# A pre-norm layer on eight cores: a new table of places for the attention's pieces, the sigmoid on ScalarE, W_o in eight loads, the scale diagonals on GpSimd

### Which function is being tuned?

```python
# x: (16, 2048, 1024); _silu, reshapes and casts cut
def attn(x):                       # x already normed
    delta = sigmoid(x @ W_t.T + b_t) * 0.99 + 0.01
    Bu    = x @ W_b.T + b_b        # 16 states
    A_exp = exp(A * delta)
    h     = scan(h = A_exp * h + Bu, along the sequence)
    y     = h @ W_c.T + b_c + x * D
    return y @ W_o.T + b_o

def bitlinear(x, w):               # ternary weights, one scale for each row of w
    scale = clip(mean(abs(w), axis=1), 1e-5)
    return x @ (clip(round(w / scale), -1, 1) * scale).T

def ffn(x):                        # hidden size 4096
    h = bitlinear(x, w_fc) + gate * (x @ v.T @ fast_b.T @ u.T)
    return bitlinear(relu(h) ** 2, w_proj)

x = x + attn(layernorm(x))
x = x + ffn(layernorm(x))
```

### Which lines change?

Each engine's pieces of the attention get new places, 0 to 43 instead of 0 to 33. Tile 0 and tile 1 take three places in two steps, later tiles one place in a unit. On ScalarE and VectorE the attention's piece of a unit comes before the `relu` or `square` of that unit in tiles 1 to 7. The sigmoid is exp(-ln(1 + exp(-z))) on ScalarE in place of an add and a reciprocal on VectorE. W_o is loaded in eight parts behind units 11 to 18 in place of one load behind unit 10. The 32 diagonals are made on GpSimd.

```diff
-LAG = 7
-LEAD0 = 22
+LAG = 6
+LEAD0 = 23
...
-    def first_pos(u):
-        return u + 4 if u < 12 else u - 1 if u >= 17 else -1
-    def place(i, unit_no):
-        return unit_no - LEAD0 if i == 0 else unit_no
+    def three_in_two(k):
+        return range(max(3 * k // 2, 0), max(3 * (k + 1) // 2, 0))
+    def at_step(u):
+        if u < 9:
+            return three_in_two(u + 4)
+        return three_in_two(u - 3) if u >= 16 else range(0)
+    def at_chunk(i, unit_no):
+        return three_in_two(unit_no - LEAD0) if i == 0 else range(unit_no, unit_no + 1)
...
     # SyncE: the four x blocks come first (two of them stood behind unit 3)
-        sy.dma_start(out=wo_s[:], in_=woT.rearrange("(c p) m -> p c m", p=P)).then_inc(d_wo, 16)
...
         for u in range(11, NU):
             load_unit(u)
+            if u < 11 + DCH:
+                sy.dma_start(out=wo_s[:, u - 11], in_=woT[P * (u - 11):P * (u - 11) + P, :]
+                             ).then_inc(d_wo, 16)
...
     # GpSimd, behind spill(1), the stores of the second group
-        load_x(1)
+        for c in range(NFC):
+            g.wait_ge(v_sc, DCH + c + 1)
+            if c >= 2:
+                g.wait_ge(p_wt, NPJ + 2 * (c - 1))
+            g.tensor_scalar(out=dg[:, c % 2], in0=ident[:], scalar1=sfc[:, c % 2:c % 2 + 1],
+                            scalar2=None, op0=ALU.mult).then_inc(g_dg, 1)
+            if c == 12 or c == 14:
+                load_x(c // 2 - 2)
+        load_x(6)
+        load_x(7)
...
     # ScalarE
         def scan_in(g):
...
+            sc.wait_ge(a_q, 3 * g + 1)
+            sc.activation(out=e1[:], in_=e1[:], func=AF.Ln, bias=1.0).then_inc(a_q, 1)
         def decay(g):
-            sc.wait_ge(v_q, g + 1)
+            sc.wait_ge(a_q, 3 * g + 2)
+            sc.activation(out=e1[:], in_=e1[:], func=AF.Exp, scale=-1.0).then_inc(a_q, 1)
+            sc.wait_ge(a_q, 3 * g + 3)
...
     # ScalarE (VectorE likewise, with square)
                 for unit_no in range(2 * HCH):
+                    if i + 1 < NT:
+                        attention(at_chunk(i, unit_no), i + 1)
                     if unit_no < HCH:
                         relu(i, unit_no)
-                    if i + 1 < NT:
-                        attention(place(i, unit_no), i + 1)
...
     # VectorE: sigmoid(g) (add 1, reciprocal) and the diagonal in ternary(u) go
```

More of the change, by code:

```diff
@@ L196, in build_nc @@
     d_y = [sem(f"d_y{i}") for i in range(NXF)]
-    g_ms, g_id, g_v, g_gt = sem("g_ms"), sem("g_id"), sem("g_v"), sem("g_gt")
+    g_ms, g_id, g_v, g_gt, g_dg = (sem("g_ms"), sem("g_id"), sem("g_v"), sem("g_gt"),
+                                   sem("g_dg"))
     p_gt, p_woc, p_t1, p_b, p_y, p_wt = (sem("p_gt"), sem("p_woc"), sem("p_t1"),
@@ L205, in build_nc @@
                                           sem("a_e1"), sem("a_z"), sem("a_xp"))
+    a_q = sem("a_q")
     a_ln2, a_r2, a_n2, a_we, a_relu = (sem("a_ln2"), sem("a_r2"), sem("a_n2"),
@@ L210, in build_nc @@
                                            sem("v_wb"), sem("v_woc"))
-    v_bn1, v_s1, v_n1, v_q1, v_q, v_h0, v_h = (sem("v_bn1"), sem("v_s1"), sem("v_n1"),
-                                               sem("v_q1"), sem("v_q"), sem("v_h0"),
-                                               sem("v_h"))
+    v_bn1, v_s1, v_n1, v_h0, v_h = (sem("v_bn1"), sem("v_s1"), sem("v_n1"), sem("v_h0"),
+                                    sem("v_h"))
     v_a, v_bn2, v_s2, v_nm = sem("v_a"), sem("v_bn2"), sem("v_s2"), sem("v_nm")
@@ L269, in load_x1 @@
             sy.dma_start(out=xf[:, k], in_=x1_d[s]).then_inc(d_x1l[k], 16)
-        for s in range(2):
+        for s in range(4):
             sy.dma_start(out=xa[:, s], in_=x_in[s]).then_inc(d_x0[s], 16)
@@ L277, in sync_program @@
         sy.dma_start(out=dd_s[:], in_=dd8).then_inc(d_dd, 16)
-        for s in range(2, 4):
-            sy.dma_start(out=xa[:, s], in_=x_in[s]).then_inc(d_x0[s], 16)
         for u in range(4, 11):
             load_unit(u)
-        sy.dma_start(out=wo_s[:], in_=woT.rearrange("(c p) m -> p c m", p=P)).then_inc(d_wo, 16)
         sy.dma_start(out=wce_s[:], in_=wce.rearrange("(c p) m -> p c m", p=P)).then_inc(d_wce, 16)
@@ L304, in spill, with load_x @@
                 g.dma_start(out=xn2_d[s], in_=xn2[:, s % 2]).then_inc(d_x2s[s % 2], 16)
[L306 to L314, removed]
+        def load_x(s):
+            k = s % NXA
+            g.wait_ge(a_n2, s - NXA + 1)
+            g.wait_ge(d_x1s[k], 16 * (s // NXA))
+            if s == 6:
+                g.wait_ge(v_tn, NU)
+            g.dma_start(out=xa[:, k], in_=x_in[s]).then_inc(d_x[k], 16)
         def store_y(s):
@@ L348, in gpsimd_program @@
                 if i + 2 < NT:
-                    load_x(i + 2)
+                    for s in range(4 * i + 8, 4 * i + 12):
+                        load_x(s)
             for s in range(4 * i + (2 if i == 0 else 0), 4 * i + 4):
@@ L390, in scan_in @@
             sc.activation(out=e1[:], in_=pT[32:32 + NS, 0:256], func=AF.Exp, scale=-1.0,
-                          bias=nbt[:, 0:1])
+                          bias=nbt[:, 0:1]).then_inc(a_q, 1)
             sc.activation(out=bu[:], in_=pT[0:NS, 0:256], func=AF.Identity,
                           bias=bb_s[:, 0:1]).then_inc(a_z, 1)
+            sc.wait_ge(a_q, 3 * g + 1)
+            sc.activation(out=e1[:], in_=e1[:], func=AF.Ln, bias=1.0).then_inc(a_q, 1)
         def decay(g):
-            sc.wait_ge(v_q, g + 1)
+            sc.wait_ge(a_q, 3 * g + 2)
+            sc.activation(out=e1[:], in_=e1[:], func=AF.Exp, scale=-1.0).then_inc(a_q, 1)
+            sc.wait_ge(a_q, 3 * g + 3)
             sc.activation(out=e1[:], in_=e1[:], func=AF.Exp, scale=A99[:, 0:1],
@@ L410, in norm2, with attention @@
                           bias=nm2[:, g % 2, k:k + 1]).then_inc(a_n2, 1)
-        def attention(pos, t):
+        def attention(places, t):
             a, b = 2 * t, 2 * t + 1
[L414 to L444, removed]
+            for pos in places:
+                if pos == 3:
+                    rstd1(a)
+                if pos == 7:
+                    evict1(2 * a)
+                if pos == 9:
+                    rstd1(b)
+                if pos == 10:
+                    evict1(2 * a + 1)
+                if pos == 13:
+                    scan_in(a)
+                if pos == 14:
+                    decay(a)
+                if pos == 16:
+                    evict1(2 * b)
+                if pos == 19:
+                    evict1(2 * b + 1)
+                if pos == 23:
+                    scan_in(b)
+                if pos == 24:
+                    decay(b)
+                if pos == 29:
+                    rstd2(a)
+                if pos == 32:
+                    norm2(2 * a)
+                if pos == 33:
+                    norm2(2 * a + 1)
+                if pos == 39:
+                    rstd2(b)
+                if pos == 42:
+                    norm2(2 * b)
+                if pos == 43:
+                    norm2(2 * b + 1)
         def abs_sum(u):
@@ L478, in relu @@
                           func=AF.Relu).then_inc(a_relu, 1)
-        attention(1, 0)
+        for k in range(4):
+            attention(three_in_two(k), 0)
         for u in range(4):
@@ L485, in scalar_program @@
                 evict_w(u - 2)
-            attention(first_pos(u), 0)
+            attention(at_step(u), 0)
             if u < 30:
@@ L491, in scalar_program @@
             c = u - NPJ - LAG
-            attention(place(0, c), 1)
+            attention(at_chunk(0, c), 1)
             if c >= 1:
@@ L499, in scalar_program @@
             relu(0, hc)
-            attention(place(0, hc), 1)
+            attention(at_chunk(0, hc), 1)
         for unit_no in range(HCH, 2 * HCH):
-            attention(place(0, unit_no), 1)
+            attention(at_chunk(0, unit_no), 1)
         for i in range(1, NT):
             for unit_no in range(2 * HCH):
+                if i + 1 < NT:
+                    attention(at_chunk(i, unit_no), i + 1)
                 if unit_no < HCH:
                     relu(i, unit_no)
-                if i + 1 < NT:
-                    attention(place(i, unit_no), i + 1)
     def vector_program(ve):
@@ L543, in norm1 @@
                                  op0=ALU.subtract, op1=ALU.mult).then_inc(v_n1, 1)
[L545 to L550, removed]
         def scan(g):
@@ L593, in shift2, with attention @@
                                     op1=ALU.mult).then_inc(v_nm, 1)
-        def attention(pos, t):
+        def attention(places, t):
             a, b = 2 * t, 2 * t + 1
[L597 to L624, removed]
+            for pos in places:
+                if pos == 0:
+                    stats1(a)
+                if pos == 4:
+                    norm1(a)
+                if pos == 6:
+                    stats1(b)
+                if pos == 10:
+                    norm1(b)
+                if pos == 17:
+                    scan(a)
```

(59 more changed lines are left out.)

### What did one profiled run look like?

One profiled execution on the slowest core, in us unless ns is written; L12 is line 12 of the kernel. 1 busy time (PEld: TensorE's weight loads), 2 busy tenths in 40 slices (PEclk: granted clock), 3 DMA queues, 4 the chain that ended last, 5 costly groups with the idle time before them and its releaser, 6 DMA issues.

```text
span 1297.0 us, 16474 instructions; the slowest of 8 cores (1284.8 to 1297.0 us)
## 1 busy us (share of the span) xinstructions
PE 1142.4 (88%) x5868; PEld 546.4 (42%) x5868; DVE 529.3 (41%) x926; ACT 383.6 (30%) x657; POOL 76.0 (6%) x138
## 2 busy tenths in 40 slices
PE   1286569899998999999989998999989999999997
PEld 1143346544443444344434444444434444444443
DVE  4499869744333224331433233322442243321211
ACT  3467668621132104120323013210412042302300
POOL 1000200001100100010001000010001000100000
PEclk9788579999999999999999999999999999999999
DMA  9856474402600520034102510152004400131001
GB/s 264 261 155 187 155 207 139 142 33 99 195 1 33 195 78 20 33 130 126 37 17 84 161 65 1 49 180 87 12 33 147 114 33 33 65 98 65 1 33 49
DMA packets 66801, 123.66 MB, mean 95 GB/s; under 512 B 38017, under 2 KB 39041, under 8 KB 66706
## 3 DMA queue, kind: packets, MB, share of 16 engines
q1 hardware_dynamic: 49778, 65.55, 18.1%
q0 software_dynamic: 16944, 57.06, 11.9%
HBM read 72.69 MB, written 41.94 MB: 88 GB/s over the span
## 4 chain that ended last, share of the span: by engine, by line
PE 75%; DVE 7%; issue 6%; DMA 4%; SPq 3%; ACT 3%; POOL 0%; DVEq 0%; ACTq 0%; POOLq 0%
PE bank L879 32%; PE bank L863 30%; PE bank L805 7%; DMA xn2T<-xn_d 2%; ACT r L477 2%; SPq L283 1%; DVE tern L655 1%; DVE xa L569 1%; DVE tern L661 1%; DMA xf<-wproj 1%; PE bank L788 1%; PE bank L779 1%; PE bank L807 1%; DVE e L550 1%; SPq L284 1%
## 5 line engine op out<-in xcount | busy, mean ns | idle before, releaser
L863 PE MATMUL bank<-xn2T,w 128*128 128x512 bf16 x2048 | 468.2, 383 | 11.7 <-DMA xn2T<-xn_d 11.7
L879 PE MATMUL bank<-w,r 128*128 128x512 fp8e4 x2048 | 445.1, 379 | 2.1 <-DVE srow L753 2.1
L477 ACT ACTIVATE r<-bank 128x512 bf16<-128x512 f32 x256 | 152.8, 597 | 694.1 <-PE bank L863 693.8
L863 PEld LDWEIGHTS bank<-xn2T,w 128*128 128x128 bf16 x2048 | 200.2, 99 | 245.5 <-issue 23.5
L879 PEld LDWEIGHTS bank<-w,r 128*128 128x128 bf16 x2048 | 200.2, 98 | 243.0 <-issue 2.3
L667 DVE TENSOR_TENSOR r<-r 128x1024 bf16<-128x1024 bf16 x128 | 88.2, 689 | 328.4 <-ACT r L477 328.4
L673 DVE TENSOR_TENSOR bank<-bank,srow 128x512 f32<-128x512 f32 x64 | 44.8, 699 | 334.1 <-PE bank L879 334.1
L805 PE MATMUL bank<-wod,xnT 128*128 128x512 bf16 x512 | 126.1, 391 | 32.5 <-DVE xa L569 30.5
L805 PEld LDWEIGHTS bank<-wod,xnT 128*128 128x128 bf16 x512 | 49.2, 99 | 98.0 <-issue 45.0
L836 PE MATMUL bank<-ident,tern 128*128 128x128 bf16 x256 | 26.5, 266 | 68.2 <-DVE tern L661 60.6
L836 PEld LDWEIGHTS bank<-ident,tern 128*128 128x128 bf16 x256 | 20.7, 120 | 80.6 <-issue 80.3
(11 more groups left out here) (87 smaller groups left out, 653.1 us busy)
## 6 DMA issues: line engine op xcount, KB each, us to landing
x_d<-xa POOLq DMA_DIRECT2D x32, 512.0 KB, 3.9
xf<-x_d SPq DMA_DIRECT2D x32, 512.0 KB, 3.2
y_out<-xf POOLq DMA_DIRECT2D x32, 512.0 KB, 2.9
xa<-x_in POOLq DMA_DIRECT2D x28, 512.0 KB, 6.5
xf<-wfc SPq DMA_DIRECT2D x18, 512.0 KB, 3.9
xn_d<-xn POOLq DMA_DIRECT2D x32, 256.0 KB, 2.3
wu_w<-wproj SPq DMA_DIRECT2D x12, 512.0 KB, 14.5
wu_w<-wfc SPq DMA_DIRECT2D x12, 512.0 KB, 4.3
```

Source lines behind the costliest of these rows:

```text
L477: sc.activation(out=r2[:, hc], in_=pF[(HCH * i + hc) % 3][:], func=AF.Relu).then_inc(a_relu, 1)
L863: last = te.matmul(pF[n % 3][:], w1[:, hc, dc], xn2T[:, dc], start=(dc == 0), stop=(dc == DCH - 1))
L879: last = te.matmul(pO[n % 2][:], r2[:, hc, P * (s % 4):P * (s % 4) + P], w2[:, 4 * half:4 * half + 4, hc], start=(hc == 0), stop=(hc == HC ...
```

### How long did it take before?

| | us |
|---|---|
| time, median of 3 runs (lowest to highest) | 1298.87 (1295.82 to 1299.48) |
| the profiled execution's own time | 1298.54 |
| its span, slowest core (all cores) | 1297.0 (1284.8 to 1297.0) |
| TensorE matmuls busy | 1142.4 (88%) |
| VectorE busy | 529.3 (41%) |
| ScalarE busy | 383.6 (30%) |
| GpSimd busy | 76.0 (6%) |

### What happened to the run time?

The edit saved 3.4% of the run time.

The kernel after took 1255.0 us (median of three runs, 1254.0 to 1255.2) against 1299.2 us: ratio 0.9663, 95% interval 0.9642 to 0.9684, about 44 us less. Runs in which one die had a lower TensorE clock are left out of this; the profiled execution of the kernel after was such a run on cores 0 to 2 (slowest core 1273.8 us), so its rows here are those of core 5, on the other die, where the span is 1243.3 us (1294.4 us on core 5 of the kernel before).

The account below looks back on a forecast made before the run. The prediction took loads to bound the start until about 60 us, then a nearly full VectorE, and TensorE from about 265 us. Its terms, 33 + 6 + 4 - 3 = 40 us off 1298.9, gave 1259 us, range 1241 to 1281.

Parts of the forecast that it names:

- The waits of TensorE in the tiles: From about 265 us on, 41.9 us of idle time for residuals and before transposes; some 33 us expected back.
- The table takes it away: New places, with the attention's piece before the square, remove most of TensorE's 41.9 us of waits; some 33 us back.
- The forecast's example, residual 0: At place 18 behind chunk 17's square, wanted by `attention_out` 2; afterwards it needs no matmul younger than chunk 19.
- W_o in eight loads, 6 us: Start until about 60 us: units come between W_o's parts, but its first use at step 12 waits; perhaps 6 us gained.
- VectorE relieved, 4 us: After about 60 us, VectorE is near full and loses the sigmoid and the diagonals: 4 us more gained.
- The row of VectorE near full: After the load-fed start, VectorE is busy 18.7 of 20 us; moving work off it was to gain 4 us.
- The row of 16.7 us of SyncE's queue: In the start, the single W_o load holds SyncE's queue for 16.7 us and the next unit lands at 60 us.
- The diagonals on GpSimd: Before 265 us, the first diagonal waits in GpSimd's order for the fourth norm and its store: about 3 us lost.
- the strongest way to a loss: Diagonals come about 1.5 us after the ternary weights in 32 folding steps: 48 us, ending near 1307 us; slower 0.08.
- A chunk or more after: In the attention, transposes come a chunk or more after norm and copy, and residual 0's output follows chunk 22.
- a start of the wrong sign: Before 265 us: 6 us gained from W_o, 4 us from relieving VectorE, 3 us lost to the first diagonal.

Follow-up runs that it names:

- the moved work alone: Kernel before, old places and order, with the sigmoid on ScalarE, W_o in eight loads, four x blocks first and the diagonals on GpSimd: 1284.8 us, ratio 0.9902.
- the table and order alone: Kernel after with the sigmoid and diagonals back on VectorE, W_o in one load and the x blocks as before: 1253.1 us, ratio 0.9668.

### Why the time came out inside the range, and two of its terms did not

**The main cause.** 57 us of the time of tiles 1 to 6 (the six that hold the attention of the tile after them) went because VectorE and ScalarE now do the attention's piece of a unit where it no longer waits behind the `square` or `relu` of a chunk that TensorE has only just computed. Exchanging only that order in the old kernel took these tiles from 834.9 to 777.5 us and the whole from 1296.9 to 1238.5 us. The kernel after with the old order put back, its new places kept, has lost nearly all of the waits too (787.0 us). About 11 us were lost again before tile 1, nearly all by laying the first two tiles' attention three places in two steps. The net is 44 us on the slowest core.

**The waits of TensorE in the tiles: right in cause, undersized.** The forecast took 33 of the 41.9 us of listed waits. All of them went, and 15 us more: 57.1 us. What a wait costs is more than its listed idle time. On core 5 a tile took 139.6 us before (424.3 to 564.0 us) with 7.0 us of listed idle time in it, and 129.6 us after. Of the remaining 3.1 us, 1.7 are the clock. After TensorE's wait of 2.24 us for a residual in tile 2, which ended at 529.36 us, the granted clock in stretches of 2 us was 0.88, 0.50 (the 1.2 GHz level) and 0.76, which at full clock would have taken 0.24, 1.0 and 0.48 us less, 1.7 us in sum:

```profile
529.00:531.00 2.00, 1.64 (x7) 0.76 (x8) 1.46 (x3) 0.00 (x0) 0.53 (x1) 0.88 0.12 39
531.00:533.00 2.00, 2.00 (x6) 0.69 (x5) 0.34 (x2) 0.00 (x0) 0.00 (x0) 0.50 0.57 225
533.00:535.00 2.00, 2.00 (x9) 0.80 (x8) 0.00 (x0) 0.02 (x1) 0.00 (x0) 0.76 0.02 6
```

In five of the six tiles of core 5 before, the FFN's first half took 84.4 us and in one 82.7 us, the same 1.7 us apart. The other 1.4 us show when the matmuls of this tile are set one by one beside those of the old kernel with the order exchanged, where TensorE runs the same program. Each of the five listed waits puts the next matmul off by 0.16 us more than its listed idle time, 0.8 us in all (the group behind the 2.24 us wait starts 4.12 us after the one before it, 1.73 us where nothing waits). Three gaps too short for the list put it off by 0.19, 0.24 and 0.19 us. The Trainium skill, "TensorE: Matmul & The Clock Gate", section "Wait — 56ns, not 53.3ns?", gives 426.7 ns from start to start of 512-column matmuls at the lower level and 215.7 ns at the upper; in stretches of this trace without waits eight of them took 1.73 us, 216 ns each, which agrees, and at a granted clock of 0.50 they started 0.43 us apart, as it says of the lower level.

**"The table takes it away": only one of two sufficient reasons.** The forecast named both distance and order and priced them as one. The order does it alone (777.5 us for the six tiles), the distance nearly so (787.0 us, with the sigmoid off VectorE as well), so the larger part of the change, the table, was not needed for the gain. The forecast's example, residual 0, is the shortest of the three waits in a tile (0.54 us); the long ones, 2.24 and 2.31 us, are for residuals behind the square of their own unit. In the old kernel a residual two places behind its output was late only because a square that wants the current chunk stood between.

**W_o in eight loads, 6 us, and VectorE relieved, 4 us: wrong in place.** With the old places and order, the moved work alone was worth 5.6 us before tile 1, somewhat less than forecast, and 8.3 us in the tiles, where none was forecast: the 1.74 us reciprocal on VectorE was itself one of the things in front of a residual (about 5 us), and fewer tiles had a fall of the clock. Beside the new table no gain shows: 1255.0 us with it, 1253.1 us without, and the intervals of the two ratios overlap. Why its 5.6 us at the start vanish there stays open; the lists of core 5 name a part, TensorE's waits for ScalarE's copies before 172 us, which are 6.4 us with it, 2.2 us without, and none with the moved work on the old places. The row of VectorE near full, 18.7 of 20 us from 80 to 100 us, was no sign of what the moved work would give: there VectorE is busy 17.7 us with the moved work alone and 13.1 us with the table and order alone (core 5), and the diagonals were made on it only from 148.5 us on, 0.25 us each. The row of 16.7 us of SyncE's queue, which the forecast read as the W_o load, stands at the load behind it (L283, `wce_s`). On core 5 it was 13.6 us; with W_o split, 13.0 us remained at the next load, and TensorE waited 9.6 us for W_o, for which it did not wait before. The Trainium skill, "Perfetto Trace Analysis", section "DMA Optimizations", says that splitting transfers can let some start sooner and the whole end sooner where the DMA engines are generally idle. Here they were 0.92 to 1.00 busy in the three stretches of 20 us up to 60 us on core 5 of the kernel after, so the case it names was not this one.

**The diagonals on GpSimd: no cost in the kernel after.** The forecast took 3 us for the first one behind the stores, and as the strongest way to a loss 1.5 us on each of 32; no row behind it gave that price. One took 1.09 us by the profile, 32 of them 34.7 us, and no core of the kernel after lists a wait of TensorE for GpSimd. With the moved work alone, where the second group's stores stand behind the first two diagonals, TensorE waited once, 2.2 us.

**"A chunk or more after": the step that failed.** The forecast put every consumer a chunk or more behind its producer. That is true of tiles 2 to 7, one place a unit. It did not follow the three-in-two rule into tiles 0 and 1. In tile 1 a copy and the transpose behind it share a step, and TensorE waits 1.8 us twice for `xnT` and 1.2 us for `carry` (core 5) where it had no such wait. In tile 0 a residual comes one step behind its output instead of two, and VectorE, which makes the ternary weights there, stands 6 to 7 us in front of residuals on cores 4 to 7 (none listed before), with the table and order alone. The start was to become 7 us shorter and became about 11 us longer. With the table and the order alone tile 1 started at 348.6 us; with tile 0 on its old places at 344.1 us; with tile 1 too at 339.5 us; with the old constants as well at 337.9 us, where it had stood before the change (337.6 us). So an undersized gain (57 for 33) and a start of the wrong sign (about +11 for -7) met near 1259 us: that the sum came within 4 us of the measured 1255.0 us is luck.

### What carries over to other kernels?

An engine that runs in order can be late for the bottleneck while it is mostly idle (VectorE, 41% busy), when work that is ready stands behind an instruction that waits for the bottleneck's newest result; put the ready work first, and try that one edit before a new schedule. Price a wait of TensorE at more than its idle time where rows behind such waits show a lower clock: here 57 us came back for 42 us of listed waits. A schedule that is good at one piece a unit is not the same schedule at three pieces in two units: follow each producer and consumer pair into the denser part. Here the new table set the same trap in tile 0 that it took out of the tiles behind it.

### What did the runs show of the hardware?

Waits of nearly the same length did not treat the clock alike: behind the one of 2.24 us the granted clock fell to 0.50 in a stretch of 2 us, behind the one of 2.31 us that ended at 551.65 us in the same tile it stayed at 1.00 (the row of 531 us stands above):

```profile
551.00:553.00 2.00, 1.35 (x7) 0.67 (x8) 1.10 (x2) 0.00 (x0) 0.00 (x0) 1.00 0.00 0
553.00:555.00 2.00, 2.00 (x11) 0.92 (x10) 0.00 (x0) 0.00 (x0) 0.00 (x0) 1.00 0.00 0
```

A reciprocal of 16x256 numbers took 1.74 us on VectorE, against 0.27 us for an addition on the same tile, and so cost as much as one FFN chunk on TensorE (1.73 us).
